# A graph network's per-node gathers: VectorE instead of GpSimd copies the table indices

**Trace summary.** The page is one execution under the profiler, slowest core; times in us unless marked ns, Lnnn a source line. Parts: engine busy times, 40 slices in busy tenths (PEclk is TensorE's granted clock), DMA queues, the critical chain, the costliest instruction groups (busy, mean ns, idle before and its releaser), DMA issues. The chain is left out here.

```text
span 3620.2 us, 68843 instructions
## 1 busy us (share of the span) xinstructions
PE 3089.3 (85%) x16716; PEld 2396.1 (66%) x16716; DVE 2484.8 (69%) x6175; ACT 1712.3 (47%) x3945; POOL 2236.4 (62%) x2370
## 2 busy tenths in 40 slices
PE   4878871699999999999969999999884657999998
PEld 2333330588888888888858888888884545666665
DVE  4233336677777777777758888888884556877877
ACT  1222221122222222222238888888884555777777
POOL 7777776434443334443457777777767766766765
PEclk8998885799999999999989999999996678999999
DMA  5444441011111111111134444444447885666665
GB/s 164 157 155 151 156 146 49 27 47 53 47 46 53 53 51 53 53 42 52 50 84 142 147 147 142 150 144 151 143 136 197 227 225 171 204 203 199 209 203 189
DMA packets 266413, 453.88 MB, mean 125 GB/s; under 512 B 57704, under 2 KB 182602, under 8 KB 265974
## 3 DMA queue, kind: packets, MB, share of 16 engines
q1 hardware_dynamic: 193934, 334.36, 28.5%
q0 software_dynamic: 72128, 118.90, 12.4%
q10 hardware_dynamic: 296, 0.00, 0.0%
HBM read 332.66 MB, written 183.59 MB: 143 GB/s over the span
## 5 line engine op out<-in xcount | busy, mean ns | idle before, releaser
L834 DVE SCALAR_TENSOR_TENSOR acc<-bank,beta_cols_sb,acc 128x256 f32<-128x256 f32 x1176 | 506.2, 477 | 266.5 <-PE bank L897 263.0
L895 PE MATMUL bank<-w_hi,hi 128*128 128x512 f32 x1568 | 615.0, 392 | 15.5 <-POOL lo L766 15.5
L897 PE MATMUL bank<-w_hi,lo 128*128 128x512 f32 x1568 | 610.9, 390 | 0.0
L896 PE MATMUL bank<-w_lo,hi 128*128 128x512 f32 x1568 | 610.8, 390 | 0.0
L1453 POOL DMA_INDIRECT gin_e<-gcn_tab,lidx_e x392 | 400.8, 1022 | 180.5 <-issue 94.9
L1069 POOL DMA_INDIRECT gin<-gat_tab,lidx x392 | 395.3, 1008 | 179.6 <-POOL lidx L1065 84.8
L766 POOL TENSOR_TENSOR lo<-dt,hi 128x1024 fp32r<-128x1024 f32 x49 | 117.2, 2392 | 594.3 <-ACT hi L800 581.2
L807 ACT ACTIVATE acc<-bank,beta_cols_sb 128x256 f32<-128x256 f32 x392 | 164.6, 474 | 655.7 <-PE bank L897 641.7
L1474 PE MATMUL bank<-wc,rt_e 128*128 128x256 f32 x1568 | 409.2, 384 | 0.0
L895 PEld LDWEIGHTS bank<-w_hi,hi 128*128 128x128 f32 x1568 | 294.8, 188 | 75.2 <-issue 15.7
L897 PEld LDWEIGHTS bank<-w_hi,lo 128*128 128x128 f32 x1568 | 294.7, 188 | 61.4
(11 more groups left out here) (228 smaller groups left out, 8124.2 us busy)
## 6 DMA issues: line engine op xcount, KB each, us to landing
x_tab<-xo SPq DMA_DIRECT2D x98, 520.0 KB
xin<-in_x SPq DMA_DIRECT2D x98, 512.0 KB, 3.8
x1in<-x_tab SPq DMA_DIRECT2D x98, 512.0 KB
out_x<-xo_e SPq DMA_DIRECT2D x98, 512.0 KB, 2.9
gat_tab<-grow SPq DMA_DIRECT2D x49, 520.0 KB, 3.7
gcn_tab<-trow SPq DMA_DIRECT2D x49, 520.0 KB
diff_t<-d_t SPq DMA_DIRECT2D x49, 512.0 KB, 3.2
dt<-diff_t SPq DMA_DIRECT2D x49, 512.0 KB, 3.9
```

Of the source, the lines that this page charges most:

```text
L834: nc.vector.scalar_tensor_tensor(acc[:, t % 2, h, :], bank[n][:, h * D:(h + 1) * D], beta_cols_sb[:, 2 * n + h, bass.ds(u, 1)], acc[:, t % ...
L895: nc.tensor.matmul(bank[n][:, :], hi[:, s, a, e], w_hi[:, a, w], start=a == 0, stop=False)
L896: nc.tensor.matmul(bank[n][:, :], hi[:, s, a, e], w_lo[:, a, w], start=False, stop=False)
L897: last = nc.tensor.matmul(bank[n][:, :], lo[:, s, a, e], w_hi[:, a, w], start=False, stop=a == A - 1)
```

**Old kernel.**

- time, median of 3 runs: 3626.14 us (3624.48 to 3628.72)
- span of the profiled execution: 3620.2 us
- TensorE busy: 3089.3 us (85%)
- VectorE busy: 2484.8 us (69%)
- GpSimd busy: 2236.4 us (62%)
- ScalarE busy: 1712.3 us (47%)
- gathers of gat_tab on GpSimd, 392: 395.3 us, from 1852.8 to 2691.6 us
- gathers of gcn_tab on GpSimd, 392: 400.8 us, from 2997.2 to 3598.2 us

**Computes.**

```python
def _L0_gnn_ref(x, edge_index, W, att_src, att_dst, bias_gat, gate_weights, ln_gamma, ln_beta, Wo, bo):
    ...
    h = jnp.einsum('nf,hfd->hnd', x, W)
    ...
    agg, _ = jax.lax.scan(head_step, jnp.zeros((N, D), x.dtype), (h, e, gw))   # segment softmax and sum per head
    agg = agg + gw @ bias_gat
    res = agg + x[:, :D]
    mu = jnp.mean(res, axis=-1, keepdims=True)
    var = jnp.var(res, axis=-1, keepdims=True)
    ln = ln_gamma * (res - mu) * jax.lax.rsqrt(var + LN_EPS) + ln_beta
    return ln @ Wo.T + bo

def _L1_gnn_ref(h, edge_index, edge_attr, W1, b1, W2, b2, Wc, bc):
    ...
    norm = dinv[row] * ew * dinv[col]
    x = h @ Wc
    msg = x[row] * norm[:, None]
    out = jax.ops.segment_sum(msg, col, num_segments=N) + bc
    return out

x = _layernorm(x + _L0_gnn_ref(x, ...), axis=-1)
x = _layernorm(x + _L1_gnn_ref(x, ...), axis=-1)
```

**Change tried.** In both per-node phases the copy of a block's indices from last_sb to lidx moves from GpSimd's `gather` to a new step `indices` of VectorE's pipeline. VectorE's other steps are given 8 more tiles of lag in the first phase and 12 in the second, so that the copy stands 8 and 12 tiles ahead of VectorE's place in the pipeline; it is listed last within a turn. GpSimd's gather waits for the copy's semaphore, and the wait for the slot's earlier gathers goes to VectorE.

```diff
+        IDX_AHEAD = 8
+        IDX_AHEAD_E = 12
...
                     def gather(b, s, q, last):
                         hold(pool, c_fill, b + 1, pool_gate)
-                        if isinstance(b, int):
-
-                            pool.wait_ge(c_last, 16)
-                            if b >= SL:
-                                pool.wait_ge(c_last_rest, 32)
-                        hold(pool, c_rows[s], 16 * TB * q, pool_gate)
-                        nc.gpsimd.tensor_copy(lidx[:, s, :], last_sb[:, bass.ds(b, 1), :].rearrange("p o t -> p (o t)")
-                                              ).then_inc(c_lidx, 1)
                         hold(pool, c_lidx, b + 1, pool_gate)
...
                 def _(dve):
+                    def indices(g, r, q):
+                        if r % TB == 0:
+                            s = r // TB
+                            if isinstance(g, int):
+
+                                dve.wait_ge(c_last, 16)
+                                if g >= SL * TB:
+                                    dve.wait_ge(c_last_rest, 32)
+                            wait_reuse(dve, c_rows[s], 16 * TB * q)
+                            nc.vector.tensor_copy(lidx[:, s, :], last_sb[:, bass.ds(SL * q + s, 1), :]
+                                                  .rearrange("p o t -> p (o t)")).then_inc(c_lidx, 1)
+
...
-                    pipeline(dve, NT, U, U, [(2, x_low), (RES_LAG + 1, add_rows), (RT_LAG + 2, res_low),
-                                             (OUT_LAG + 1, add_residual), (OUT_LAG + 2, stats2), (OUT_LAG + 3, aggregate2),
-                                             (RES_LAG + 5, scale), (OUT_LAG + 5, scale2), (OUT_LAG + 6, shifts2)])
+                    pipeline(dve, NT, U, U, [(IDX_AHEAD + 2, x_low), (IDX_AHEAD + RES_LAG + 1, add_rows),
+                                             (IDX_AHEAD + RT_LAG + 2, res_low), (IDX_AHEAD + OUT_LAG + 1, add_residual),
+                                             (IDX_AHEAD + OUT_LAG + 2, stats2), (IDX_AHEAD + OUT_LAG + 3, aggregate2),
+                                             (IDX_AHEAD + RES_LAG + 5, scale), (IDX_AHEAD + OUT_LAG + 5, scale2),
+                                             (IDX_AHEAD + OUT_LAG + 6, shifts2), (0, indices)])
...
                     def gather(b, s, q, last):
                         hold(pool, e_fill, b + 1, pool_gate)
-                        hold(pool, e_rows[s], 16 * TB * q, pool_gate)
-                        nc.gpsimd.tensor_copy(lidx[:, s, :], last_sb[:, bass.ds(b, 1), :].rearrange("p o t -> p (o t)")
-                                              ).then_inc(e_lidx, 1)
                         hold(pool, e_lidx, b + 1, pool_gate)
...
                 def _(dve):
+                    def indices(g, r, q):
+                        if r % TB == 0:
+                            s = r // TB
+                            wait_reuse(dve, e_rows[s], 16 * TB * q)
+                            nc.vector.tensor_copy(lidx[:, s, :], last_sb[:, bass.ds(SL * q + s, 1), :]
+                                                  .rearrange("p o t -> p (o t)")).then_inc(e_lidx, 1)
+
...
-                    pipeline(dve, NT, U, U, [(0, mix_rows), (4, add_residual), (5, stats), (6, aggregate), (8, scale), (9, shifts)])
+                    pipeline(dve, NT, U, U, [(IDX_AHEAD_E, mix_rows), (IDX_AHEAD_E + 4, add_residual), (IDX_AHEAD_E + 5, stats),
+                                             (IDX_AHEAD_E + 6, aggregate), (IDX_AHEAD_E + 8, scale), (IDX_AHEAD_E + 9, shifts),
+                                             (0, indices)])
```

**Estimate beforehand.** GpSimd was taken to bound the attention phase, with TensorE almost equal after the change and the limit in the last phase; 69 + 25 = 94 us less gives 3532 us, stated as 3535 us for hand-over costs, range 3500 to 3585.

**Effect.** New time over old: 0.9669, so faster.

The changed kernel takes 3506.82 us (median of 4 runs, 3501.08 to 3508.72) against 3625.99 us before: a ratio of 0.9669, with a 95% interval of 0.9655 to 0.9682, or 119 us less. The profiled execution has a span of 3506.9 us, against 3620.2 us.

What follows compares the result with a forecast made beforehand.

Steps and rivals of the forecast that it cites:

- both terms of the sum: Time to come back: 69 us in the attention phase (gathers of gat_tab) and 25 us in the last phase.
- That GpSimd set the pace of the attention phase: Phase gathering gat_tab: GpSimd pauses for no other engine; its block goes from 8.63 to 7.87 us.
- The price per block, 0.76 us: Attention phase: 0.18 us copy plus 0.88 us wait, less 0.30 us gather issue; 69 us over 91 blocks.
- That TensorE would become the limit of the last phase: Last phase: GpSimd's block falls from 6.19 to 5.43 us, below TensorE's 5.86 us busy per block.
- only its 25.2 us of idle time come back: Last phase: with TensorE as limit, the gain is its idle 25.2 us of 480 us.
- VectorE's 196 copies cost nothing worth booking: VectorE, busy 653.4 of 790 us and 378.5 of 480 us, gains 196 tiny copies; nothing booked.
- The danger named: Both phases: gathers wait for VectorE's earlier blocks, rows land about 0.3 us per block late, about 3680 us; slower given 0.04.

**Why the prediction was right in direction and range, and where its terms were off.**

The forecast was 91 us less, and the kernel lost 119 us; both terms of the sum came out larger, 77.0 us for 69 us and 37.7 us for 25 us. The main cause is that a gather no longer stands right behind the copy of the indices that it needs. Before the change GpSimd copied 128x4 indices in 0.18 us and its first gather then started 0.88 us after the copy's end. In both per-node phases GpSimd was the engine that waited for no other, so this pause was in the path of every one of the 98 blocks of each phase. The copies' place in time, far more than the engine, decides: with all copies left on GpSimd but made well ahead of their gathers, the kernel took 3512.90 us (ratio 0.9702) against 3506.82 us (0.9669) for the change. With them on GpSimd and ahead in the attention phase, but still directly in front of their gathers in the last phase, the last phase kept its 623.0 us. With the copies on VectorE but little ahead it took 4016.66 us in one run, where a gather again started 0.88 us after the copy's end and the copy itself came late.

**That GpSimd set the pace of the attention phase, and its wait for the copy was the part to remove: right.** The forecast was that the block would go from 8.63 to 7.87 us, with 69 us less in the phase and TensorE almost as full as GpSimd. It went to 7.80 us and the phase lost 77.0 us. TensorE's wait for xt_lo fell from 71.6 to 1.9 us, and TensorE is busy 708.1 of 710 us, so two engines do bind almost equally, and VectorE looks full beside them. That GpSimd paces it is seen when its copies stay: with them made earlier on GpSimd the block takes 7.91 us, 0.11 us more, with VectorE busy 634.7 of 700 us.

**The price per block, 0.76 us, was too small.** It was counted as 0.18 us for the copy and 0.88 us for the wait, less 0.30 us for the start of the first gather, which is the gap between two gathers. Behind a small copy whose result the gather does not need, the gap is 0.15 us. Against that, the copy took only 0.12 us of GpSimd's time and not 0.18 us, as it started, at 2200.59 us in the kernel before, while the copy ahead of it still ran:

```profile
2200.47 0.19 POOL L1082 COPY dinv_of<-gin 128x4 f32<-128x4 f32 x1
```

So 0.12 + 0.88 - 0.15 = 0.85 us is near to what the block lost, 8.63 - 7.80 = 0.83 us; two errors of the term partly cancelled. The term was also counted for the 91 blocks of a window and not for the whole phase: from first to last gather the time fell by 84.3 us (838.8 to 754.5). About 7 us of it were given back behind the last gather, where 31.2 us to the next phase's first gather became 38.5 us.

**That TensorE would become the limit of the last phase: right; that only its 25.2 us of idle time come back: too small.** The phase lost 37.7 us. From about 3 us behind the phase's first gather (3000 us before, 2925 us after) to the end of the span, TensorE's idle time fell from 42.7 us to 13.9 us. The forecast took the idle time of the middle 480 us only. Another 9.4 us are busy time: 577.5 us before and 568.0 us after for 2744 matmul records each. Most of them go with the granted clock, which the sum had left at its level. Before, the clock fell from 2.4 to 1.2 GHz three times between 3100 and 3580 us, each time right behind a wait of TensorE for rows that VectorE had not yet mixed (2.3 to 3.5 us in the 10 us ahead of it). After, it stays at 2.4 GHz from 2931.8 to 3501.8 us. One of the three falls in the kernel before, with the stretch ahead of it:

```profile
3330.00:3339.40 9.40, 6.38 (x32) 3.94 (x31) 5.22 (x20) 4.87 (x11) 5.53 (x7) 1.00 0.66 195
3339.40:3342.80 3.40, 3.40 (x10) 2.29 (x11) 2.95 (x13) 1.98 (x4) 2.21 (x4) 0.50 0.21 48
```

and a stretch of the changed kernel:

```profile
3400.00:3450.00 50.00, 50.00 (x243) 32.48 (x241) 44.55 (x167) 38.96 (x87) 35.90 (x36) 1.00 0.73 222
```

At 1.2 GHz, the start of the phase included, TensorE spent 17.7 us on 54 matmuls before and 3.0 us on 10 after. At the 0.206 us of a matmul at 2.4 GHz (445.00 us for 2158) this makes about 6 of the 9.4 us, an estimate; the rest was not isolated.

**That VectorE's 196 copies cost nothing worth booking: wrong as a cost, right for the pace.** VectorE's busy time rose from 2484.8 to 2575.8 us, 91 us, or 0.46 us a copy. Yet with the change in the attention phase alone, where a copy takes 0.14 us, the gathers kept the same pace (753.6 us from first to last against 754.5 us). What the copies may cost is the end of the phase: in that run the phase was 7.8 us shorter with the same code. There VectorE's last use of gathered rows came 11.5 us after the last gather, in the changed kernel 18.5 us, and the next phase's first gather moved with it. VectorE, busy 709.8 of 710 us with the long copies, had no idle time in which to catch up; in the other run it was busy 635.9 of 685 us. That the long copies cause this is argued, not shown; no run changed them alone. Nor is it known whether every execution of the changed kernel has them: one was traced, the slowest of the four (3508.72 us; the fastest took 3501.08 us).

**The danger named, gathers that start too late because VectorE's program order holds up the copy: real, and avoided by the lead.** With 0 tiles of lead in the attention phase and 4 in the last, instead of 8 and 12, the last phase took 984.4 us and not 585.3 us. The price put on it, about 3680 us, was far too small for that case: copy, gathers, landing and VectorE's next copy form a circle, which lasted 9.9 us a block in that run, where TensorE's 28 matmuls need 5.8 us at 0.206 us each.

**What to carry to other kernels.**

Where one engine paces a phase, look for a small instruction whose result the next one on that engine needs: its price is the pause behind it (here 0.88 us behind 0.18 us of work), and moving it ahead on the same engine, with other work between it and its use, won most of it here (107 of 119 us). Moving it to another engine as well takes its own time off the path (about 0.1 us a block here), but that pays only with enough lead for the whole circle from copy to first use. After such a change read which engine is full next, and take the idle time of the whole phase, start and end included, as what can come back.

**What was not expected of the hardware.**

The same copy of 128x4 integers on VectorE took 0.14 us (median) when it fell among GpSimd's gathers, and 0.80 us (up to 3.03 us) when it met GpSimd's 2.4 us addition of two SBUF operands. In the traced execution of the changed kernel the two engines fell into a rhythm in which 91 of the 98 copies met the addition; the other seven took at most 0.17 us. The copy then ended as the addition did (2206.82 and 2206.78 us), as the timelines of VectorE and GpSimd there show (start, duration, instruction):

```profile
2204.37 2.41 POOL L1071 TENSOR_TENSOR xb<-xin,out_bias 128x1024 f32<-128x1024 f32 x1
...
2205.96 0.14 DVE L1258 RECIPROCAL rstd<-rstd 128x4 f32<-128x4 f32 x1
2206.02 0.80 DVE L1203 COPY lidx<-last_sb 128x4 int32 x1
```

With the change in the attention phase alone the same code ran in a rhythm without that meeting:

```profile
2204.35 0.15 DVE L1258 RECIPROCAL rstd<-rstd 128x4 f32<-128x4 f32 x1
2204.41 0.15 DVE L1203 COPY lidx<-last_sb 128x4 int32 x1
```

The Trainium skill, "SBUF — State Buffer", section "Who interferes with whom", says that VectorE and GpSimd share a pair of SBUF ports which one of them holds for a whole instruction, so that a copy on VectorE in a mode that uses the pair waits until GpSimd's instruction is over. The trace agrees: each of the 91 copies ended 0.03 to 0.04 us after the addition.
